# The last tile of the top tower: its features copied earlier, its first layer split in two

### What does this kernel compute?

```python
e = jnp.stack([tbl_f[ids[:, f]] for f in range(32)], axis=1)      # 512 x 32 x 32
prev, outs = e, []
for W in (filter_0, filter_1):                                    # to 128 maps each
    z = jnp.einsum('bhd,bmd->bhmd', e, prev).reshape(b, h * m, d)
    prev = relu(jnp.einsum('bpd,pn->bnd', z, W[0]))
    outs.append(prev)
z = jnp.sum(jnp.concatenate(outs, axis=1), axis=-1)               # 512 x 256
h = jnp.concatenate([z, dense_ctx], axis=1)                       # 512 x 272
h = relu(h @ W_top1 + b_top1)                                     # 512 x 512
h = relu(h @ W_top2 + b_top2)                                     # 512 x 256
y = h @ W_top3                                                    # 512 x 1
```

### What does the change do?

On PE, the last tile's first layer is split: for each of its four blocks of 128 units, the matmuls with the dense columns and with `f1` (`late_first`) come before the second half of EARLY's second layer, and the matmul with `f2` (`late_first_end`) comes after it. On ACT, the copy of LATE's features stands between the two second-layer relus of EARLY, and EARLY's output is copied after LATE's four first-layer relus instead of before them. The diff, cut to its core:

```diff
@@ PE
+            def late_first(m):
+                maps, cols = slice(m * P, (m + 1) * P), slice(LATE.start * P, LATE.stop * P)
+                if m == 0:
+                    pe.wait_ge(stt_done, STT_CHUNK * CHUNKS)
+                nc.tensor.matmul(banks[4 + m][:, 0:P], wt1_d_r[:, maps], dense_t[:, cols], start=True, stop=False)
+                nc.tensor.matmul(banks[4 + m][:, 0:P], wt1[:, 0, maps], f1[:, cols], start=False, stop=False)
+
+            def late_first_end(m):
+                maps, cols = slice(m * P, (m + 1) * P), slice(LATE.start * P, LATE.stop * P)
+                if m == 0:
+                    pe.wait_ge(mlp_copied, 2)
+                nc.tensor.matmul(banks[4 + m][:, 0:P], wt1[:, 1, maps], f2[:, cols], start=False, stop=True).then_inc(h1_full, 1)
...
             mlp_second(EARLY, banks[0:4], 0)
             turn_features(LATE, banks[3])
+            for m in range(HID1 // P):
+                late_first(m)
             mlp_second(EARLY, banks[0:4], 1)
             for m in range(HID1 // P):
-                mlp_first(LATE, banks[4:8], m)
+                late_first_end(m)
             mlp_third(EARLY, banks[2])
             for m in range(HID2 // P):
                 mlp_second(LATE, banks[4:8], m)
@@ ACT
-            for tiles, hidden in (EARLY, banks[0:4]), (LATE, banks[4:8]):
...
-                if not part:
-                    copy_features(LATE, banks[3])
                 act.wait_ge(y_full, part + 1)
-                nc.scalar.activation(y_sb[:, cols], hidden[2][0:1, 0:n], ACT.Copy).then_inc(y_ready, 1)
+                nc.scalar.activation(y_sb[:, cols], bank[0:1, 0:cols.stop - cols.start], ACT.Copy).then_inc(y_ready, 1)
+
+            mlp_hidden1(EARLY, banks[0:4])
+            mlp_hidden2(EARLY, banks[0:4], 0)
+            copy_features(LATE, banks[3])
+            mlp_hidden2(EARLY, banks[0:4], 1)
+            mlp_hidden1(LATE, banks[4:8])
+            mlp_out(EARLY, banks[2])
+            for m in range(HID2 // P):
+                mlp_hidden2(LATE, banks[4:8], m)
+            mlp_out(LATE, banks[6])
```

More of the change, by code:

```diff
@@ L435, in mlp_first @@
             def mlp_first(tiles, hidden, m):
-                part, cols = mlp_part(tiles), slice(tiles.start * P, tiles.stop * P)
+                cols = slice(tiles.start * P, tiles.stop * P)
                 n = cols.stop - cols.start
                 if m == 0:
[L439 to L444, removed]
+                    pe.wait_ge(mlp_copied, 1)
+                    pe.wait_ge(mlp_in, 16 * MLP_DMAS)
+                if m == 2:
                     pe.wait_ge(products, STEPS * GROUPS)
@@ L676, in _, with mlp_hidden1, mlp_hidden2, mlp_out @@
                 group(g)
-            for tiles, hidden in (EARLY, banks[0:4]), (LATE, banks[4:8]):
+            def mlp_hidden1(tiles, hidden):
                 part, cols = mlp_part(tiles), slice(tiles.start * P, tiles.stop * P)
-                n = cols.stop - cols.start
                 for m in range(HID1 // P):
                     act.wait_ge(h1_full, HID1 // P * part + m + 1)
[L682 to L685, removed]
-                if not part:
-                    copy_features(LATE, banks[3])
-                act.wait_ge(y_full, part + 1)
-                nc.scalar.activation(y_sb[:, cols], hidden[2][0:1, 0:n], ACT.Copy).then_inc(y_ready, 1)
+                    nc.scalar.activation(h1[:, m, cols], hidden[m][:, 0:cols.stop - cols.start], ACT.Relu,
+                                         bias=bt1[:, m:m + 1]).then_inc(h1_ready, 1)
+            def mlp_hidden2(tiles, hidden, m):
+                part, cols = mlp_part(tiles), slice(tiles.start * P, tiles.stop * P)
+                act.wait_ge(h2_full, HID2 // P * part + m + 1)
+                nc.scalar.activation(h2[:, m, cols], hidden[m][:, 0:cols.stop - cols.start], ACT.Relu,
+                                     bias=bt2[:, m:m + 1]).then_inc(h2_ready, 1)
+            def mlp_out(tiles, bank):
+                part, cols = mlp_part(tiles), slice(tiles.start * P, tiles.stop * P)
+                act.wait_ge(y_full, part + 1)
+                nc.scalar.activation(y_sb[:, cols], bank[0:1, 0:cols.stop - cols.start], ACT.Copy).then_inc(y_ready, 1)
[8 more added lines that the diff above has]
+            mlp_out(LATE, banks[6])
         @block.vector
```

### Where does the old version spend its time?

How to read it: one execution, slowest core, us unless ns; L and a number is a source line. 1 busy time by engine, 2 the same in 40 slices (tenths; PEclk the granted TensorE clock), 3 DMA queues, 4 the chain that set the end, 5 groups by cost and what they waited for, 6 DMA issues and landing times.

```text
span 911.8 us, 14538 instructions
## 1 busy us (share of the span) xinstructions
PE 886.2 (97%) x3955; PEld 722.4 (79%) x3955; DVE 776.5 (85%) x2399; ACT 764.2 (84%) x2460; POOL 722.2 (79%) x592
## 2 busy tenths in 40 slices
PE   7589999999999999999999999999999999999998
PEld 7468888888888788888888788888888878888874
DVE  6768888888888988889888988888888998888882
ACT  1398998888989888898988889998988888998862
POOL 6568888888888888898988889887777777777670
PEclk9899999999999999999999999999999999999999
DMA  8200000000000000000000000000000000000000
GB/s 231 74 3 4 3 4 4 3 4 3 4 3 4 3 4 3 5 3 4 3 4 4 4 3 3 4 2 1 1 1 1 1 1 1 0 1 1 2 0 1
DMA packets 11129, 9.22 MB, mean 10 GB/s; under 512 B 4326, under 2 KB 9718, under 8 KB 11047
## 3 DMA queue, kind: packets, MB, share of 16 engines
q1 hardware_dynamic: 5489, 4.98, 2.0%
q0 software_dynamic: 3520, 1.81, 1.2%
q10 hardware_dynamic: 2038, 1.50, 0.6%
HBM read 8.28 MB, written 0.00 MB: 9 GB/s over the span
## 4 chain that ended last, share of the span: by engine, by line
PE 90%; DVE 5%; issue 1%; ACT 1%; DMA 1%; ACTq 1%
PE bank L383 24%; PE bank L387 24%; PE bank L384 24%; PE bank L363 3%; PE bank L374 3%; PE bank L375 3%; PE bank L377 3%; DVE sb_acc L876 2%; DMA sb_w0t_b<-w_b 1%; PE bank L355 1%; PE bank L457 1%; DVE sb_w0m L854 1%; PE bank L369 1%; PE bank L510 1%; PE bank L448 1%
## 5 line engine op out<-in xcount | busy, mean ns | idle before, releaser
L643 ACT ACTIVATE sb_prod<-bank,sb_emb 128x128 f32<-128x128 f32 x2048 | 576.9, 376 | 88.0 <-PE bank L387 84.4
L876 DVE SCALAR_TENSOR_TENSOR sb_acc<-bank,sb_emb,sb_acc 128x128 f32<-128x128 f32 x1792 | 503.1, 343 | 48.7 <-PE bank L387 48.6
L383 PE MATMUL bank<-sb_w_hi,sb_c_hi 128*128 128x512 f32 x1024 | 403.6, 394 | 2.4 <-DVE sb_acc L876 1.7
L387 PE MATMUL bank<-sb_w_hi,sb_c_lo 128*128 128x512 f32 x1024 | 399.6, 390 | 0.0
L384 PE MATMUL bank<-sb_w_lo,sb_c_hi 128*128 128x512 f32 x1024 | 399.3, 390 | 0.0
L282 POOL TENSOR_TENSOR sb_gpair<-sb_prod 128x1024 f32<-128x1024 f32 x128 | 307.9, 2406 | 111.5 <-ACT sb_prod L643 111.5
L383 PEld LDWEIGHTS bank<-sb_w_hi,sb_c_hi 128*128 128x128 f32 x1024 | 192.5, 188 | 43.8 <-DVE sb_acc L876 3.2
L387 PEld LDWEIGHTS bank<-sb_w_hi,sb_c_lo 128*128 128x128 f32 x1024 | 192.2, 188 | 41.7 <-DVE sb_c_lo L812 0.4
L384 PEld LDWEIGHTS bank<-sb_w_lo,sb_c_hi 128*128 128x128 f32 x1024 | 192.6, 188 | 40.0
L285 POOL TENSOR_TENSOR sb_gsum<-sb_gpair 128x512 f32<-128x512 f32 x128 | 176.1, 1376 | 10.0
L273 POOL DMA_INDIRECT sb_emb<-tbl,sb_ids x110 | 106.3, 966 | 22.4 <-issue 8.5
(11 more groups left out here) (116 smaller groups left out, 453.7 us busy)
## 6 DMA issues: line engine op xcount, KB each, us to landing
sb_emb<-tbl,sb_ids POOLq DMA_INDIRECT x110, 2.4
sb_prod<-tbl SPq DMA_DIRECT2D x9, 125.0 KB
sb_wt<-W_top SPq DMA_DIRECT2D x2, 512.0 KB, 6.9
sb_prod<-tbl SPq DMA_DIRECT2D x3, 140.0 KB
sb_gpair<-tbl ACTq DMA_DIRECT2D x3, 140.0 KB
sb_gfold<-tbl ACTq DMA_DIRECT2D x2, 140.0 KB
sb_w0m<-w_a ACTq DMA_DIRECT2D x1, 256.0 KB
sb_w0m_b<-w_b ACTq DMA_DIRECT2D x1, 256.0 KB
```

The lines of the kernel that those rows point to most:

```text
L383: nc.tensor.matmul(bank[:, :], hi, w1_hi[:, cols], start=True, stop=False)
L387: nc.tensor.matmul(bank[:, :], lo, w1_hi[:, cols], start=False, stop=True).then_inc(full, 1)
L643: last_product = nc.scalar.activation(prod[:, k % PROD_RING, cols], bank[:, cols], ACT.Copy, scale=emb[:, t, h, d0 + c:d0 + c + 1])
L876: nc.vector.scalar_tensor_tensor(out=so_far, in0=bank[:, j * MAPS:(j + 1) * MAPS], scalar=emb[:, t, h, d:d + 1], in1=before, op0=ALU.mult, ...
```

### How long did it take before?

| | us |
|---|---|
| median of three runs | 915.59 |
| lowest and highest of the three | 913.98, 916.6 |
| the profiled execution, its own time | 913.69 |
| its span in the trace | 911.8 |
| PE busy in the span | 886.2 (97%) |
| DVE busy | 776.5 (85%) |
| ACT busy | 764.2 (84%) |
| POOL busy | 722.2 (79%) |

### Faster or slower?

New time over old: 0.997, so close to no change.

| | before | after |
|---|---|---|
| median of 22 runs, us | 915.36 | 912.23 |
| lowest and highest, us | 912.68, 917.5 | 911.0, 914.09 |
| ratio after to before, 95% interval | | 0.997 (0.9962 to 0.9979) |
| time and span of the profiled execution, us | 913.69, 911.8 | 911.0, 909.2 |
| start of EARLY's second layer to issue of the store, us | 894.67 to 910.26: 15.59 | 894.05 to 907.59: 13.54 |

A forecast was written before the change was run, and what follows sets the result against it. PE was taken to bound the stretch, running without a break except for two gaps. Closing them, 0.84 + 1.07 = 1.9 us, takes 915.59 to 913.7 us, 8 in 10 within 911.9 to 915.5.

The forecast's parts named there:

- The two gaps close: PE's idle 0.84 us before the last tile's first layer and 1.07 us before its second layer should both vanish.
- The second gap came from the output copy standing ahead of the relus: On ACT, the other tiles' output copy (906.02, 0.48 us) delays four relus to 906.40, though their sums were complete near 904.5.
- What the copy needs to get out of the way: Before the last tile's first layer: matmuls moved ahead give the features' copy time to finish, so the 0.84 us gap vanishes.
- those 2.3 us and the 2.75 us: Time for the features' copy: 2.3 us of first-layer matmuls moved ahead, 2.75 us of the other tiles' second-layer half.
- the 1.3 us of the parts left behind: Four first-layer parts needing copied features, about 0.32 us each, cover the relu the output layer needs, about 0.5 us.
- The size: On PE's path to the end, both gaps add: 0.84 + 1.07 = 1.9 us saved, 0.21%.
- The strongest way to slower: Open first-layer sums or split order cost PE about 1.5 us, both gaps kept: 917.1 us; slower by over 0.3% 0.05.

### Why the prediction came out right, and which step was wrong

The forecast was 913.7 us, a gain of 1.9 us; measured were 912.23 against 915.36 us, with an interval of the gain from 1.9 to 3.5 us. The whole time came out 1.5 us under the forecast, so it bears the mechanism out less well than the changed stretch does: from the start of the other tiles' second layer to the store, the traces show 15.59 us before and 13.54 after, a gain of 2.05. The forecast gave 0.74 to a difference within 0.3% and 0.21 to a gain above that; the interval, 0.21 to 0.38%, leaves open which of the two it was.

The main cause is ACT's order: two copies that stood in the wrong place of its list each kept PE waiting. The copy of the last tile's features stood behind a relu that waits for more of PE's work, and the copy of the other tiles' output stood ahead of four relus whose inputs were there. With only these two copies moved in ACT's list and PE's list left as it was, the stretch took 13.54 us, to the hundredth what it takes with the whole change.

**The two gaps close.** Shown. The forecast said that the idle 0.84 us before the last tile's first layer and the idle 1.07 us before its second layer would both vanish. They did: the trace after shows no idle time of PE at either place. Moving the features' copy alone gave 0.91 us, moving the output copy alone 1.13 us, and their sum of 2.04 is the 2.05 us of the whole change. Putting the output copy back brought the 1.07 us back.

**The second gap came from the output copy standing ahead of the relus.** Shown. The four relus had their sums near 904.5 us, but the copy ahead of them in ACT's list waited for PE's output layer, and they began only at 906.40. The Trainium skill, page "PSUM — Partial Sum Buffer", section "Engine vs sequencer instructions", states that ScalarE's queue is strictly first in, first out; the traces agree, as the relus never passed the copy and ran under the output layer (902.69 to 903.82 us) once they stood first.

**What the copy needs to get out of the way: here a step of the forecast was wrong.** It said that the features' copy "now has those 2.3 us and the 2.75 us" of the second layer's half to finish in, as if the matmuls moved ahead had a share in closing the first gap, and that the 1.3 us of the parts left behind covered the relu that the output layer needs. The runs showed that neither is needed. Without the split the copy was still done 1.83 us before PE asked for it, and the relu was covered by the whole first layer instead of its last part: it ended 2.90 us before the output layer started (902.96 and 905.86 us). The split alone, with ACT's list as before, left both idle times standing and made the stretch 0.19 us longer. The copy's place between the two relus closes the gap; the split adds nothing to it. The 1.3 us were too large as well: with the whole change the parts left behind took 0.98 us (902.01 to 902.99), and those moved ahead 2.59. The relu still ended in time, but only 0.20 us before the output layer (902.79 and 902.99), so the split used up most of the slack that the relu has without it.

**The size.** The idle times add to 1.91 us, the stretch gained 2.05. An idle time in the profile begins at the end of the last matmul, and a stream of matmuls overlaps those ends. From start to start, the step around the first gap shrank by 0.92 us and that around the second by 1.14, each 0.07 to 0.08 us more than its idle time. The Trainium skill, page "TensorE: Matmul & The Clock Gate", section "Step-by-step: what each phase is for", states that the drain of one matmul overlaps the next one's fill. The rows agree in kind: four matmuls of the output layer last 1.45 us, but the next matmuls start 1.38 us after the start of these when nothing is waited for.

**The strongest way to slower** was that open sums and a split order would cost PE about 1.5 us in reloading and bank switching, with both gaps kept. The split alone kept both gaps and did cost, but 0.19 us; with both gaps closed it cost nothing, as the stretch took 13.54 us with it and without it.

**What stays open.** The medians differ by 3.13 us, about 1 us more than the stretch that was changed. The interval reaches down to 1.9 us, so the 2.05 us of the traces are enough for it. The instructions ahead of that stretch are the same in all these kernels, but their time scatters from execution to execution. ACT writes the first block of first-layer maps to SBUF at 43.59 us in the trace after:

```profile
43.59 0.60 ACT L638 ACTIVATE sb_c_hi<-bank 128x512 fp32r<-128x512 f32 x1 [2.12 <-PE bank L542]
```

In the trace with the split undone it is 46.40 us:

```profile
46.40 0.60 ACT L637 ACTIVATE sb_c_hi<-bank 128x512 fp32r<-128x512 f32 x1 [4.14 <-PE bank L540]
```

The trace before has it at 44.56 us, and two traces of one and the same kernel, the one with the output copy moved alone, have it at 45.99 and 45.17. From there to the changed stretch all eight traces took 850.1 to 850.5 us, so nearly all of this scatter lies in the first 46 us. It goes with the clock: from 30 to 45 us the mean granted clock was 0.85 to 0.87 in the four traces that reach this point by 44.6 us, and 0.73 to 0.79 in the other four. So a single span can't size a gain of 2 us: the span of the changed kernel without the split was 912.0 us, above the 911.8 of before, while its stretch was 2.05 us shorter.

Executions with a like clock can be compared. Their mean granted clock was 0.996, 0.994 or 0.993, and it is on record for the 22 of the kernel after and for 45 of the kernel before, which are other executions than those of the median above. In this order of the clock the mean times are 913.88, 914.71 and 916.10 us before and 911.83, 912.63 and 914.09 after. The differences, 2.05, 2.08 and 2.01 us, are close to the 2.05 of the traces, though the last rests on a single execution after. That leaves the rest of the medians' difference to which executions were drawn: 11 of the 45 before had 0.993 and 1 of the 22 after, and the 45 have a median of 914.6 us, 0.8 us under that of the table. Whether the change itself makes the lower clock rarer is not shown; the last section has what bears on it.

### What carries over to other kernels?

Where PE waits at the end of a kernel, read the list of the engine that it waits for first: a copy that waits for a late matmul must not stand ahead of work whose inputs are there. Undo the parts of a change one by one: here two copies moved in ACT's list were the whole gain in the changed stretch, and the split of PE's work, the larger edit, gave nothing. For a gain of 0.2% compare the stretch from start to start in the two traces, since the start of the program scatters by more than that (43.59 to 46.40 us here).

### What did the runs show of the hardware that had not been expected?

In one execution with the output copy moved alone, the granted clock was 0.59 from 904.7 to 908.9 us, so for most of it the lower of its two levels, 1.2 GHz instead of 2.4. PE had stood idle for 0.84 us until 902.40 and had then worked for 2.3 us at a clock of 1.00. The stretch from the other tiles' second layer to the store took 1.53 us longer than in a second trace of the same kernel (15.99 against 14.46 us). That trace had the same idle of 0.84 us and a clock of 1.00 throughout this stretch, as had the two traces of other kernels with that idle time: it need not bring the clock down. The Trainium skill, page "TensorE: Matmul & The Clock Gate", section "What's actually happening", states that the clock is set by how busy the engine has been recently. The one drop here did come behind an idle time, but as three traces with the same idle time show none, these rows don't settle it.

The clocks of all executions give a hint. Three kernels keep the idle 0.84 us: the one before, the one with the output copy moved alone and the one with the split alone. In them 15 of 66 executions had a mean granted clock of 0.993, and the traced drop is in one of the 15. In the four kernels without that idle time it was 1 of 52. So the idle time may make such a drop likelier, and closing it may then save more than the 0.91 us seen in the traces. This is not shown, as the other 14 have no trace that would tell where their clock was low.
